# A graph layer on one core: f16 operands and a DMA turn for the last FFN product, and the first tile's work moved between the passes

### What does this kernel compute?

```python
xn = layernorm(x)
x = x + gnn(xn) + mix(xn)
#   gnn: aggregate rows by edges (norm[:, None] * h[col]), h = xn @ W.T + b
#   mix: linear attention, phi = elu + 1:  q, k, v by head, kv = phi_k.T @ v,
#        ctx = phi_q @ kv / (phi_q . k_sum + eps),  ctx @ Wo
x = x + ffn(layernorm(x))
# ffn:
h = swiglu(flat @ w1.T)                              # 32 wide
routed = sum over e of (h * w_se[:, e:e+1]) @ w2[e].T  # top 2 of the 8 experts by w_se
return swiglu(flat @ w_in.T) @ w_out.T + routed
```

### Which lines change?

The second FFN product takes f16 operands: `w2` and `w_out` are loaded in pass 1, scaled by a power of two, split into high and low parts by GpSimd in 11 steps of pass 1, and turned by DMA into `wf`. The weighted hidden values `hall` (8 experts and the shared one, 288 wide) are split by ScalarE and VectorE into `hst` and turned by DMA into `hT`; TensorE's transposes fall away. There are still 14 products of 512 columns per tile, now after `fin`. The jobs "wo" and "w2" leave the preparation. ScalarE takes the elu of tile t+1 first in a step, and `a` ahead of `y`. Between the passes tile 0 is loaded, normalised and turned during the chain of the sums, its `q` product runs ahead of M, and the elementwise work for tiles 0 and 1 stands between the 16 pieces of M; the first two parts of tile 0's mix run after pieces 13 and 14.

```diff
+    FFN_PARTS = ((0, 0), (0, 2), (1, 1), (1, 3), (2, 4), (3, 5), (4, 6))
+        wf = sb("wf", [P, 7, D], F16)
+        hT = sb("hT", [P, 5, P], F16)
+        hst = sb("hst", [P, 5 * P], F16)
...
-        JOBS = ([("w", c, h) for c in range(C) for h in range(2)] + [("fin", c, 0) for c in range(C)]
-                + [("wo", 0, h) for h in range(2)] + [("w2", g, h) for g in range(NGRP) for h in range(2)])
+        JOBS = ([("w", c, h) for c in range(C) for h in range(2)] + [("fin", c, 0) for c in range(C)])
...
+                if t.base <= NEXP:
+                    e = t.base
+                    sp.wait_ge(job_done, 2 * C)
+                    sp.dma_start(w2cat[:, :, e * HID:(e + 1) * HID],
+                                 (w2[e] if e < NEXP else w_out).rearrange("(n p) h -> p n h", p=P)).then_inc(w2_loaded, 16)
+                if t.base - W2_FROM - 5 in W2_TURNS:
+                    k = W2_TURNS.index(t.base - W2_FROM - 5)
+                    r = slice(2 * k, min(2 * k + 2, 7))
+                    sp.wait_ge(w2_staged, k + 1)
+                    sp.dma_start_transpose(wf[:, r, :].rearrange("p r (n m) -> p (r n) m", m=P),
+                                           staging[k % 3][:, 0:(r.stop - r.start) * D]).then_inc(wf_loaded, 16)
...
+                if o.within(NT):
+                    wait(sp, ffn_done, count_of(o - 1, 2, 2))
+                    sp.wait_ge(h_lo, count_of(o, 1, 1))
+                    sp.dma_start_transpose(hT[:, :, :], hst[:, :]).then_inc(hT_loaded, 16)
...
+                if 0 <= t.base - W2_FROM - 5 < W2_STEPS:
+                    stage_w2(t.base - W2_FROM - 5)
...
+            normalise(Tile(0))
+            x_high(Tile(0))
             act.wait_ge(mid_pe, 1)
...
             act.wait_ge(mid_dve, MID_SCALE)
-            for j in range(2 * C):
-                act.wait_ge(m_done, j + 1)
-                act.activation(m_hi[:, j // 2, (j % 2) * HALF:(j % 2 + 1) * HALF], bank(4 + j % 4), ACT.Copy,
-                               scale=s_m).then_inc(m_hi_done, 1)
+            m_high(0, 2)
+            elu(Tile(0), 0)
+            m_high(2, 4)
+            elu(Tile(0), 1)
+            m_high(4, 6)
+            act.wait_ge(mid_dve, MID_ALL)
+            y_high(Tile(0))
+            m_high(6, 8)
+            normalise(Tile(1))
+            m_high(8, 9)
+            x_high(Tile(1))
+            m_high(9, 12)
+            a_high(Tile(0))
+            m_high(12, 2 * C)
+            y_high(Tile(1))
 
             def step(t):
                 n, f, p, o = t + 1, t + 2, t - 1, t - 2
+                if n.within(NT):
+                    wait(act, a_lo, count_of(t, 2, 2))
+                    elu(n, 0)
+                    elu(n, 1)
                 if p.within(NT):
...
                 if o.within(NT):
-                    act.wait_ge(h_turned, count_of(o, 1, 1))
-                    wait(act, ffn_done, count_of(t - 3, 2, 2))
-                    act.activation(hwT_hi[:, :, :].rearrange("p c n -> p (c n)"), ps[:, 0, 0:2 * P], ACT.Copy)\
+                    act.wait_ge(gate_chain, count_of(o, GATE_N, GATE_N))
+                    wait(act, hT_loaded, count_of(o, 16, 0))
+                    act.activation(hst[:, 0:HK], hall[:, 0:HK], ACT.Copy, scale=s_h).then_inc(h_hi, 1)
...
                 if f.within(NT):
                     normalise(f)
+                    x_high(f)
                 if n.within(NT):
+                    a_high(n)
+                if f.within(NT):
+                    y_high(f)
...
+            q(Tile(0))
+            pe.wait_ge(mid_act, 6)
+            pe.wait_ge(wo_loaded, 16 * WO_LOADS)
+            for j in range(2 * C):
+                if j >= 4:
+                    pe.wait_ge(m_lo_done, j - 3)
+                if j == 3:
+                    pe.wait_ge(mid_dve, MID_SCALE)
+                pe.matmul(bank(M_BANKS[j % 4]), kvT[:, j // 2, :],
+                          worows[:, j // 2, (j % 2) * HALF:(j % 2 + 1) * HALF], start=True, stop=True)\
+                    .then_inc(m_done, 1)
+                if j == 13:
+                    mix(Tile(0), 0)
+                if j == 14:
+                    mix(Tile(0), 1)
...
-                if last:
-                    pe.wait_ge(gate_chain, count_of(o, GATE_N, GATE_N))
-                    for g in range(NGRP):
-                        pe.transpose(ps[:, 0, g * P:(g + 1) * P],
-                                     hw[:, g * EPG:(g + 1) * EPG, :].rearrange("p e h -> p (e h)"), ident[:, :])
-                    pe.matmul(ps[0:3 * HID, 0, 2 * P:3 * P], sh3[:, :].bitcast(F32), ident[:, :],
-                              start=True, stop=True).then_inc(h_turned, 1)
                 if now:
-                    mix(t, 3)
-                    mix(t, 4)
-                if last:
-                    pe.wait_ge(h_hi, count_of(o, 2, 2))
-                    pe.wait_ge(h_lo, count_of(o, 1, 1))
...
-                            thrice(bank(6 + h), hwT_hi[:, g, :], hwT_lo[:, g, :], w2_hi[:, g, cols],
-                                   w2_lo[:, g, cols], g == 0, False)
-                        pe.matmul(bank(6 + h), sh3T[:, :], wo3[:, cols], start=False, stop=True)\
-                          .then_inc(ffn_done, 1)
-                if now:
-                    mix(t, 5)
+                    for k in range(3, 7):
+                        mix(t, k)
                 if post:
                     pe.wait_ge(nT_loaded, count_of(p, 16, 16))
...
+                if last:
+                    if t.base == 2:
+                        pe.wait_ge(wf_loaded, 16 * 4)
+                    pe.wait_ge(hT_loaded, count_of(o, 16, 16))
+                    wait(pe, out_ready, count_of(t - 3, 2, 2))
+                    for h in range(2):
+                        cols = slice(h * HALF, (h + 1) * HALF)
+                        for k, r in FFN_PARTS:
+                            rows = slice(0, FFN_LAST if k == 4 else P)
+                            mm = pe.matmul(bank(6 + h), hT[rows, k, :], wf[rows, r, cols], start=(r == 0),
+                                           stop=(k == 4))
+                        mm.then_inc(ffn_done, 1)
                 if now:
-                    mix(t, 6)
                     mix(t, 7)
...
+            m_low(0, 4)
+            elu_top(Tile(0), 0)
+            m_low(4, 6)
+            low(Tile(0), y_hi, y_lo, ys, gin, s_y)
+            elu_top(Tile(0), 1)
+            m_low(6, 8)
+            dve.wait_ge(mid_act, 6)
+            z_inverse(Tile(0))
+            m_low(8, 10)
+            front_x(Tile(1))
+            m_low(10, 12)
+            a_low(Tile(0))
+            m_low(12, 2 * C)
+            low(Tile(1), y_hi, y_lo, ys, gin, s_y)
...
-                do(dve.tensor_copy(sh3[:, 0:HID], hs[:, 0:HID]))
-                do(dve.tensor_tensor(sh3[:, HID:2 * HID], hs[:, 0:HID], sh3[:, 0:HID].bitcast(F32), ALU.subtract))
-                do(dve.tensor_copy(sh3[:, 2 * HID:], hs[:, 0:HID]))
...
-                        dve.tensor_tensor(x_, bank(6 + h), x_, ALU.add).then_inc(out_ready, 1)
+                        dve.scalar_tensor_tensor(x_, bank(6 + h), o_inv, x_, ALU.mult, ALU.add).then_inc(out_ready, 1)
```

More of the change, by code:

```diff
@@ L233, in gps_layer @@
         row = sb("row", [1, 4])
-        sc = sb("sc", [P, 14])
-        (s_w, s_q, s_f, s_m, s_t, s_y, s_a, t_inv, q_inv, f_inv, q_ninv, f_ninv, tmp0, tmp1) = [
-            sc[:, k:k + 1] for k in range(14)]
+        sc = sb("sc", [P, 17])
+        (s_w, s_q, s_f, s_m, s_t, s_y, s_a, t_inv, q_inv, f_inv, q_ninv, f_ninv, tmp0, tmp1, s_2, s_h, o_inv) = [
+            sc[:, k:k + 1] for k in range(17)]
         z16 = sb("z16", [P, H])
@@ L359, in walk1, with walk2 @@
                 step(Tile(t))
-        def walk2(eng, step):
-            for t in range(-2, NT + 2):
+        def walk2(eng, step, first=-2):
+            for t in range(first, NT + 2):
                 step(Tile(t))
-        JOBS = ([("w", c, h) for c in range(C) for h in range(2)] + [("fin", c, 0) for c in range(C)]
-                + [("wo", 0, h) for h in range(2)] + [("w2", g, h) for g in range(NGRP) for h in range(2)])
+        JOBS = ([("w", c, h) for c in range(C) for h in range(2)] + [("fin", c, 0) for c in range(C)])
         GROUPS = [(end, k, min(k + 4, ET)) for end in ("dst", "src") for k in range(0, ET, 4)]
@@ L379, in gps_layer @@
         MID_KVN, MID_MAX, MID_ROW, MID_SCALE, MID_ALL = C + 13, C + 23, C + 30, C + 31, C + 39
-        GATE_EXP, GATE_N = 9, 27
+        MID_DGM = MID_KVN + C
+        M_BANKS = (0, 1, 6, 7)
+        GATE_EXP, GATE_N = 9, 24
         E_STATS, E_SCALED, E_N = 4, 6, 6
+        W2_MAX, W2_ROW, W2_SCALE = 1, 6, 13
+        W2_FROM, W2_STEPS, W2_TURNS = 10, 11, (5, 7, 10, 11)
         @block.sync
@@ L454, in _ @@
             sp.wait_ge(agg_added, 16 * ET)
-            load2(Tile(0))
+            load_x(Tile(0))
+            load_agg(Tile(0))
+            load_x(Tile(1))
             def step(t):
@@ L529, in _, with stage_w2, area @@
             pool.wait_ge(job_done, len(JOBS))
```

(199 more changed lines are left out.)

175 lines of the change are left out of this document (50 added, 125 removed).

### Where does the old version spend its time?

The page is one execution under the profiler, slowest core; times in us unless marked ns, Lnnn a source line. Parts: engine busy times, 40 slices in busy tenths (PEclk is TensorE's granted clock), DMA queues, the critical chain, the costliest instruction groups (busy, mean ns, idle before and its releaser), DMA issues.

```text
span 2745.1 us, 47754 instructions
## 1 busy us (share of the span) xinstructions
PE 2634.8 (96%) x18429; PEld 1602.4 (58%) x18429; DVE 2278.0 (83%) x5106; ACT 1242.1 (45%) x1742; POOL 387.6 (14%) x595
## 2 busy tenths in 40 slices
PE   5799999869999999999999999999999999999996
PEld 4698999835555555555555555555555555555554
DVE  6677788658888888888888888888888888888884
ACT  1477777644343443434343443434343443434341
POOL 2124444101010101011010101011010101011010
PEclk9799999979999999999999999999999999999998
DMA  9886566435656565665656566665657566666641
GB/s 294 323 310 169 156 169 168 140 79 137 142 128 154 122 149 129 147 134 136 143 127 154 122 149 126 150 135 135 146 124 154 122 149 129 146 131 139 147 94 47
DMA packets 736730, 408.56 MB, mean 149 GB/s; under 512 B 678702, under 2 KB 678702, under 8 KB 736376
## 3 DMA queue, kind: packets, MB, share of 16 engines
q1 hardware_dynamic: 720072, 342.59, 53.0%
q10 hardware_dynamic: 10672, 41.94, 3.8%
q0 software_dynamic: 5760, 20.97, 3.7%
HBM read 146.38 MB, written 93.39 MB: 87 GB/s over the span
## 4 chain that ended last, share of the span: by engine, by line
PE 89%; DVE 6%; ACT 2%; issue 1%; POOL 1%; DMA 1%; ACTq 0%; SPq 0%; DVEq 0%; POOLq 0%
PE ps L944 20%; PE ps L947 19%; PE ps L946 19%; PE ps L953 4%; PE ps L954 4%; PE ps L955 4%; PE ps L883 3%; PE ps L862 3%; PE ps L973 2%; PE ps L856 2%; PE ps L999 1%; DVE stats L1111 1%; PE ps L892 1%; PE ps L983 1%; PE ps L985 1%
## 5 line engine op out<-in xcount | busy, mean ns | idle before, releaser
L944 PE MATMUL ps<-w_hi,zreg 128*128 128x512 f16 x1264 | 482.4, 382 | 0.9 <-DMA zreg<-greg 0.9
L947 PE MATMUL ps<-w_hi,zreg 128*128 128x512 f16 x1264 | 480.6, 380 | 0.0
L946 PE MATMUL ps<-w_lo,zreg 128*128 128x512 f16 x1264 | 480.6, 380 | 0.0
L947 PE MATMUL ps<-mreg,zreg 128*128 128x512 f16 x1264 | 479.1, 379 | 0.0
L946 PE MATMUL ps<-mreg,zreg 128*128 128x512 f16 x1264 | 479.1, 379 | 0.0
L944 PE MATMUL ps<-mreg,zreg 128*128 128x512 f16 x1264 | 479.0, 379 | 0.0
L744 ACT ACTIVATE greg<-greg,sc 128x1024 f16<-128x1024 f32 x79 | 90.7, 1149 | 436.1 <-DVE greg L1401 436.1
L584 POOL TENSOR_TENSOR phi<-phi,z 128x1024 f32<-128x1024 f32 x79 | 151.2, 1914 | 856.3 <-DVE z L1390 856.3
L715 ACT ACTIVATE xn<-zreg,mv 128x1024 f32<-128x1024 f32 x79 | 98.0, 1241 | 333.2 <-POOL mv L580 333.2
L753 ACT ACTIVATE exb<-exb 128x73 f32<-128x73 f32 x79 | 21.0, 266 | 477.2 <-DVE exb L1318 477.2
L944 PEld LDWEIGHTS ps<-w_hi,zreg 128*128 128x128 f16 x1264 | 123.7, 98 | 157.2 <-issue 22.0
(11 more groups left out here) (276 smaller groups left out, 5576.7 us busy)
## 6 DMA issues: line engine op xcount, KB each, us to landing
xreg<-in_x_dram SPq DMA_DIRECT2D x156, 512.0 KB, 4.0
greg<-agg_rows SPq DMA_DIRECT2D x78, 512.0 KB, 5.0
out_dram<-zreg SPq DMA_DIRECT2D x78, 512.0 KB, 3.5
agg_rows<-zreg ACTq DMA_DIRECT2D x10, 2048.0 KB, 16.1
agg_rows<-zreg ACTq DMA_DIRECT2D x16, 1024.0 KB, 5.4
zreg<-in_L_gnn_W_dram SPq DMA_DIRECT2D x1, 4096.0 KB, 14.6
agg_rows<-zreg ACTq DMA_DIRECT2D x1, 4096.0 KB, 13.5
zreg<-in_L_mix_Wo_dram SPq DMA_DIRECT2D x2, 1536.0 KB, 7.6
```

What stands on the lines that cost most here:

```text
L944: pe.matmul(bank(4 + h), lhs[:, c, :], u_hi[:, c, cols], start=(quarter == 0 and c == 0), stop=False)
L946: pe.matmul(bank(4 + h), lhs[:, c, :], u_lo[:, c, cols], start=False, stop=False)
L947: mm = pe.matmul(bank(4 + h), lhs[:, C + c, :], u_hi[:, c, cols], start=False, stop=(quarter == 3 and c == C - 1))
```

### How fast was the old version?

| what | value |
|---|---|
| time, median of 3 | 2747.89 us |
| the profiled execution | 2746.81 us, span 2745.1 us |
| TensorE (PE) busy | 2634.8 us, 96% |
| VectorE (DVE) busy | 2278.0 us, 83% |
| ScalarE (ACT) busy | 1242.1 us, 45% |
| GpSimd (POOL) busy | 387.6 us, 14% |
| chain that ended last | PE 89%, DVE 6%, ACT 2% |
| pass 2 in its steady part, 625 to 2700 us | PE busy 2073.43 of 2075.00, DVE 1804.92, ACT 845.83; clock 1.00; DMA share 0.60 |
| between the passes, 536 to 625 us | PE busy 59.49 of 89.00, DVE 51.75, ACT 37.43; clock 0.77 |
| end, 2700 to 2745 us | PE busy 24.40 of 45.00 |

### Faster or slower?

Run time went down by 2.5%.

The kernel after takes 2679.97 us (median of 4 runs, 2679.2 to 2680.43) against 2748.15 us before (4 runs, 2744.71 to 2749.3): a ratio of 0.9754 with a 95% interval of 0.9737 to 0.9771, or 68 us less.

A forecast was written before the change was run, and what follows sets the result against it. TensorE was taken to bound pass 2. Savings of 55 (pass 2), 9 (preparation) and 15 (between passes), less 4 (pass 1) and 3 (end), gave 72 us, so 2676 us, range 2655 to 2702.

The forecast's parts named there:

- The turns of h: Pass 2, TensorE: removing the transposes of h saves 0.43 us per tile.
- f16 in place of f32r: Pass 2, TensorE: the 14 FFN products take 3.02 us instead of 3.29, 0.27 less per tile.
- TensorE stays the limit, and VectorE is the nearest: Pass 2: TensorE still sets the step, near 26.1 us; VectorE comes next with 23.3 us a tile.
- the forecast's path to a slower kernel: Pass 2: VectorE, waiting for ffn and the second normalisation, limits at 27.5 us a tile, some 2780 us; slower 0.05.
- The DMA turn of h: Pass 2: it has several us to spare, since the product now stands after fin.
- ScalarE's new order: Pass 2: it should shorten VectorE's waits, helping TensorE stay the limit; no size of its own.
- The preparation: Before the first statistics: loses the jobs from 95.43 to 105.04, about 9 us less.
- Pass 1: Pass 1: added loads, GpSimd's splitting and the maximum of w2 may give back some 4 us.
- Between the passes: Between the passes: TensorE idles 29.5 us; tile 0's work now overlaps M, half taken, 15 us less.
- The end: Last tile's chain: a DMA turn replaces a TensorE turn, about 3 us more.
- The term of pass 2: Pass 2: 0.70 us of TensorE's time saved per tile, times 79, about 55 us if nothing else binds.

### Why was the prediction right?

The time was forecast at 2676 us, in a range of 2655 to 2702, and came out at 2679.97. The main cause is the one that was forecast: about 0.73 us of TensorE's work left each step of pass 2, in which TensorE is busy without a gap: 0.43 for the transposes of h and 0.29 for products that take f16 in place of f32r. The mean step fell from 26.85 to 26.11 us, and the stretch from the first product with M to the last tile's `q` is 55.8 of the 67.0 us by which the profiled executions differ.

**The turns of h (its transposes on TensorE), forecast as 0.43 us a tile.** Right. With three such turns put back, on a constant and with nothing waiting for them, the step went from 26.12 to 26.55 us and the kernel from 2680 to 2711.9. So 32 us of the gain are the turns.

**f16 in place of f32r, forecast as 0.27 us a tile.** Right: the 14 products went from 3.32 us in the mean (3.29 and 3.34 in two steps) to 3.03, 0.29 a tile or some 22 us. It is read from the two traces, and not from a run of its own. In the trace of before one load of the f32r weights takes 0.19 us against 0.10 of an f16 one, and the f32r products start 0.23 us apart against 0.2157. The Trainium skill, on the page "TensorE: Matmul & The Clock Gate", section "Weight-path perf modes — Fast Weight Load (FWL) and DoubleRow", says that the faster weight load is used when the number of weights is 128 and the input type is not FP32; the 0.19 and 0.10 us agree with it, if f32r, which the section does not name, counts as FP32 there. That the load is why the product is slower is argued and not shown. The turns and the products together are 0.72 to 0.73 of the 0.74 us by which the mean step fell; in the 75 steps of the stretch that have an FFN product they make some 55 of its 55.8 us.

**TensorE stays the limit, and VectorE is the nearest.** Right, but much closer than the prediction made it look: it read 23.3 us of VectorE's work against a new step of 26.1 and took the 2.8 us between as room. Gaps of about 1.2 us between its instructions belong to the work, and each wait for ScalarE comes on top. What is left is 1.7 us of waiting for ScalarE's second normalisation. That this wait is room under TensorE's step is seen where TensorE's turns were put back: the step grew by 0.43 us, and this wait from 116.9 us in 69 tiles to 145.5 us in 68, by 0.45 us a tile. The runs show what little room means. With only ScalarE's `y` (the aggregated rows of tile t+2) put back ahead of its `a` (the phi of tile t+1), VectorE waits 2.3 us a tile for `a`, its round is 23.3 + 1.2 + 2.3 = 26.8 us, and the kernel takes 2732.0 us. With the elu put back behind the second normalisation as well, a second wait of 2.3 us appears, the step is 29.2 us and the kernel takes 2907.7, 160 us more than before the change. So the forecast's path to a slower kernel, VectorE as the limit, was the right one to name, though by other waits (it named those for the second FFN product and for the second normalisation; the runs showed those for `a` and for ScalarE's part of h), and ScalarE's new order is what closes it.

**The DMA turn of h, forecast to have several us to spare.** Right. In the stretch from 1500 to 1560 us it lands 3.0 to 4.8 us after its issue; the one issued at 1529.49 has landed by 1534.3, 2.7 us ahead of its product at 1537.04.

**ScalarE's new order, forecast to shorten VectorE's waits.** Right beside the other moves, as the two runs show, but the order is no gain of its own. In the kernel before, the new order alone makes 2862 us: VectorE then waits 2.0 us for the later `ns`, hands over the low part of h late, and TensorE stands 1.4 us in the middle of each step, where the second FFN product stood then. The order pays only together with other moves of the change; by the rows these are VectorE's earlier low part of h and the product's later place, which were not tried by themselves.

**The preparation, forecast as 9 us less.** 13.6 us less. In the trace of before the jobs that fell away took 105.04 - 95.43 = 9.6 us; the other 4 us come in front of them, and their cause is not settled.

**Pass 1, forecast to give back 4 us.** This term was mis-sized: 18.2 us. The estimate counted work, and the cost was a place in a queue. SyncE issues the loads of `x` and the DMA turns of `w2` in one order; a turn whose piece GpSimd had not finished held the loads behind it, and pass 1 waited for them. With the turns two steps later, and nothing else changed, the kernel takes 2669.3 us: 10.7 us of the 18.2 came from that place in the queue. With the splitting and the turns left out, pass 1 still lost 5.8 us: 2.1 for VectorE's maximum over `w2`, 1.2 for its scale, and 1.7 for products of TensorE at a granted clock of 0.70 in place of 1.00.

**Between the passes, forecast as 15 us less.** 18.3 us less from the last `kv` product to the first product with M. This is read from the traces; it was not undone in a run.

**The end, forecast as 3 us more.** 2.4 us more. The chain's end has the DMA turn of the last tile's h, 2.56 us; that it alone makes the difference was not tried.

That the time came out within 4 us is in part luck: the preparation gave 4.6 us more than forecast and the stretch between the passes 3.3, which took off most of the 14.2 by which pass 1 was worse. The term of pass 2, the largest, was right by its mechanism and its size.

### What carries over to other kernels?

Where one engine is busy without a gap, price a change by the distance between the starts of its instructions, per step; then add up the next engine's round with its gaps and with each wait for another engine, since that sum, and not its busy share, says how much of the gain is kept. An order of instructions has no worth of its own: the same order on ScalarE was worth 228 us beside the other moves and cost 116 us without them. A transfer that waits for data goes into a queue only at the place where the data is surely there, or it holds back all loads behind it; here that cost 10.7 us.

### What did the runs show of the hardware?

VectorE's addition of the bias (L1449, 512 columns from two operands in SBUF) takes 0.75 us at its shortest but 1.91 when GpSimd multiplies phi at the same time. Two rows of the timeline after, of VectorE and of GpSimd:

```profile
1506.76 1.91 DVE L1449 SCALAR_TENSOR_TENSOR zreg<-wkb,rowsum,zreg 128x512 f32<-128x512 f32 x1
```

```profile
1506.22 1.90 POOL L647 TENSOR_TENSOR phi<-phi,z 128x1024 f32<-128x1024 f32 x1 [11.00 <-DVE z L1368]
```

GpSimd ends at 1508.12, and VectorE 0.55 us later, which is less than the 0.75 us that it takes alone. The Trainium skill, on the page "SBUF — State Buffer", in the section "SBUF: two separate sides" says that VectorE's instructions with two SBUF inputs and GpSimd's instructions that read SBUF lock each other out of a shared pair of ports, and that the later one waits until the first has ended; the rows agree with it to within 0.2 us, GpSimd's times being rough. The same happens before (1.56 us, again ending 0.55 us behind GpSimd). It is over 1 us of VectorE's 26.1 us step, as much as the small gaps; no run took it away.

A wait of 2.3 us on VectorE, for ScalarE's `a`, cost 52 us in all when it was the only one, since it first took what room was left below TensorE's step; the second, for ScalarE's part of h, 2.3 us, with no room left, cost a further 176 us, which is 2.3 us in each of some 77 steps.
